# Prefix tokens of a gated linear attention layer: TensorE transposes replaced by DMA transposes from the fifth chunk on

**Trace summary.** How to read it: one execution, slowest core, us unless ns; L and a number is a source line. 1 busy time by engine, 2 the same in 40 slices (tenths; PEclk the granted TensorE clock), 3 DMA queues, 4 the chain that set the end, 5 groups by cost and what they waited for, 6 DMA issues and landing times.

```text
span 1417.8 us, 25247 instructions; the slowest of 8 cores (1407.1 to 1417.8 us)
## 1 busy us (share of the span) xinstructions
PE 1344.1 (95%) x8124; PEld 704.5 (50%) x8124; DVE 865.2 (61%) x1482; ACT 656.3 (46%) x1096; POOL 200.7 (14%) x224
## 2 busy tenths in 40 slices
PE   4999999899999999999929999999999999999999
PEld 2544444556666666666614444444444444444444
DVE  3765556278878887887724678884425425335532
ACT  1883232778778877887815545541111111111110
POOL 2110000012211221222200000101011011011011
PEclk9999999989999999999969999999999999999999
DMA  7798999435665567555473757795644844454353
GB/s 143 159 243 213 282 274 278 138 102 152 164 173 165 160 157 190 147 165 165 152 246 112 214 149 206 241 196 120 167 90 122 190 77 125 119 141 108 52 138 90
DMA packets 184017, 231.31 MB, mean 163 GB/s; under 512 B 109648, under 2 KB 128080, under 8 KB 182864
## 3 DMA queue, kind: packets, MB, share of 16 engines
q1 hardware_dynamic: 177104, 212.91, 55.1%
q0 software_dynamic: 6784, 16.78, 5.8%
HBM read 171.97 MB, written 40.89 MB: 150 GB/s over the span
## 4 chain that ended last, share of the span: by engine, by line
PE 83%; DMA 4%; ACT 4%; DVE 4%; issue 3%; POOL 0%; SPq 0%; DVEq 0%; ACTq 0%; POOLq 0%
PE ps L365 80%; PE ps L369 3%; DMA xnTb<-xnb 2%; DMA wf<-wfT 2%; ACT stg L1306 1%; DVE b_qt L882 1%; DVE STf L882 1%; ACT L1309 1%; ACT b_ok L1306 1%; DVE b_ok L879 1%; DMA qTb<-q_s 1%; ACT b_e L1306 0%; DMA stg<-wuT 0%; POOL wf L1587 0%; ACT b_QT L1306 0%
## 5 line engine op out<-in xcount | busy, mean ns | idle before, releaser
L365 PE MATMUL ps<-wgu,xnTb 128*128 128x512 fp8e4 x2048 | 448.8, 381 | 25.2 <-DMA xnTb<-xnb 25.2
L365 PEld LDWEIGHTS ps<-wgu,xnTb 128*128 128x128 bf16 x2048 | 201.4, 98 | 268.9 <-issue 31.2
L1306 ACT ACTIVATE sg<-ps,ccol 128x512 f32<-128x512 f32 x128 | 87.5, 684 | 389.7 <-PE ps L365 387.6
L879 DVE TENSOR_TENSOR gu<-ps,sg 128x512 f32<-128x512 f32 x128 | 88.1, 689 | 134.0 <-PE ps L365 117.3
L1632 POOL CAST qb<-q 128x1024 bf16<-128x1024 int8 x32 | 38.5, 1204 | 615.3 <-DVE q L874 615.3
L1306 ACT ACTIVATE stg<-stg,wsc 128x1024 f32<-128x1024 f32 x96 | 108.8, 1147 | 25.5 <-DMA stg<-wdT 24.5
L365 PE MATMUL ps<-wd,qTb 128*128 128x512 fp8e4 x512 | 112.0, 379 | 2.6 <-DMA qTb<-q_s 2.6
L882 DVE SCALAR_TENSOR_TENSOR ob<-ps,ccol,xa 128x512 f32<-128x512 f32 x32 | 24.0, 751 | 147.1 <-PE ps L365 112.4
L365 PE MATMUL ps<-wd,qTa 128*128 128x512 fp8e4 x512 | 111.8, 379 | 0.0
L954 DVE TENSOR_REDUCE part<-stg 128x1 f32<-128x1024 f32 x59 | 71.8, 1219 | 50.5 <-DMA stg<-wgT 31.1
L1129 DVE TENSOR_REDUCE ccol<-gu 128x1 f32<-128x512 f32 x128 | 87.8, 686 | 14.5 <-DVE gu L879 1.4
(11 more groups left out here) (143 smaller groups left out, 2075.2 us busy)
## 6 DMA issues: line engine op xcount, KB each, us to landing
stg<-wgT SPq DMA_DIRECT2D x64, 512.0 KB, 6.3
stg<-wuT SPq DMA_DIRECT2D x64, 512.0 KB, 5.7
stg<-wdT SPq DMA_DIRECT2D x64, 512.0 KB, 5.2
xin<-xr SPq DMA_DIRECT2D x32, 512.0 KB, 4.8
q_s<-qb SPq DMA_DIRECT2D x60, 256.0 KB, 7.3
xin<-xp SPq DMA_DIRECT2D x16, 512.0 KB, 5.7
gu_s<-stB SPq DMA_DIRECT2D x64, 128.0 KB, 5.4
at_s<-b_wo SPq DMA_DIRECT2D x32, 256.0 KB, 4.4
```

The lines of the kernel that those rows point to most:

```text
L365: return e.matmul(out=out, lhsT=lhsT, rhs=rhs, start=start, stop=stop, skip_group_check=True)
L879: return e.tensor_tensor(out=out, in0=a, in1=b, op=op)
L1306: return e.activation(out=out, in_=in_, func=func, **kw)
```

**Old kernel.**

| what | value |
|---|---|
| median of the timed runs | 1416.88 us |
| profiled execution: its time, its span | 1419.3 us, 1417.8 us |
| spans of the 8 cores | 1407.1 to 1417.8 us |
| TensorE products busy | 1344.1 us (95%) |
| VectorE, ScalarE, GpSimd busy | 865.2, 656.3, 200.7 us |
| chain that ended last: PE, DMA, ACT, DVE | 83%, 4%, 4%, 4% |
| of it, transposes on TensorE (L369) | 3% |
| prefix token load `xin<-xp`, 512 KB, x16 | 5.7 us from issue to landing (median) |

**Computes.**

```python
xn = layernorm(x)
q, k, v = silu(xn @ Wq.T), silu(xn @ Wk.T), silu(xn @ Wv.T)      # 4 heads of 256
f = log_sigmoid(xn @ Wf.T) / 8;   s = 1 - exp(f)
# scan over time: S1 = S1*exp(f) + k s^T;  ok = q S1;  qv = softmax(ok)
#                 S2 = exp(f)*S2 + s v^T;  ov = qv S2
attn = rms(silu(ov)) * g_w @ Wo.T
ffn = bitlinear(silu(bitlinear(xn, w_gate)) * bitlinear(xn, w_up), w_down)
# bitlinear: activations rounded to int8 per token, weights to {-1, 0, 1} x scale
out = x + attn + ffn
```

**Patch.** From the fifth prefix chunk on (`BY_DMA = 4`), the eight products and the copy are left out. The SyncE queue issues one DMA transpose per chunk from `xnb` to `xnTa`, right after the token load that waits for the same layer norm. The semaphores `u0` and `u1` tell its landing to those who waited for the copy or for the products. The first four chunks stay as they were.

```diff
+        BY_DMA = 4
+
+        def prefix_xT(i):
+            if i < BY_DMA:
+                return "xnT", i + 1
+            return "u%d" % (i % 2), 16 * ((i - BY_DMA) // 2 + 1)
 ...
             def a_f(i, h):
-                q.wait_ge("xnT", i + 1)
+                q.wait_ge(*prefix_xT(i))
 ...
# tensor program, loop of stage A
-                    if i + 2 < NP:
+                    if i + 2 < BY_DMA:
                         a_tr(i + 2)
 ...
             def p_apply(i):
-                q.wait_ge("xn_tr", i - 1)
+                if i - 2 < BY_DMA:
+                    q.wait_ge("xn_tr", i - 1)
+                else:
+                    q.wait_ge(*prefix_xT(i - 2))
                 ln_apply(i, p_dst(i), i % 2)
 ...
# vector program, loop of stage A
-                if i + 2 < NP:
+                if i + 2 < BY_DMA:
                     a_tc(i + 2)
 ...
# sync program
+            def prefix_transpose(i):
+                q.wait_ge("ln_out", i + 1)
+                e.dma_start(out=v3(xnTc(i), 8), in_=v3(xnb[i % 2], 8), transpose=True
+                            ).then_inc(S["u%d" % (i % 2)], 16)
 ...
                     load_x(n, ap_xr, n - NP)
+                if n - 2 >= BY_DMA:
+                    prefix_transpose(n - 2)
                 if 8 <= i < 12:
                     tile_load(i - 8)
```

More of the change, by code:

```diff
@@ L39 @@
 DMA_SIGNALS = (
-    ["x0", "x1", "t0", "t1", "a0", "a1", "y0", "y1", "z0", "z1", "gw"]
+    ["u0", "u1", "x0", "x1", "t0", "t1", "a0", "a1", "y0", "y1", "z0", "z1", "gw"]
     + ["tile%d" % i for i in range(4)] + ["store%d" % i for i in range(4)]
@@ L447, in a2_sum @@
                         q.wait_ge("a_ds", 16)
-                        q.wait_ge("xnT", 16)
+                        q.wait_ge("xnT", BY_DMA)
                     if n == NP:
@@ L913, in own_apply @@
                 if c == 0:
-                    q.wait_ge("xn_tr", 15)
+                    q.wait_ge(*prefix_xT(14))
                 else:
@@ L1348, in a2_kv @@
                     q.wait_ge("kv_ps", 2 * n + w + 1)
-                    q.wait_ge("xn_tr", 16)
+                    q.wait_ge(*prefix_xT(14))
+                    q.wait_ge(*prefix_xT(15))
                     q.wait_ge("st_sum", n - 1)
```

**After the run.** New time over old: 1.0099, so slower.

The changed kernel takes 1431.59 us (median of 4 runs); the kernel before, on the same chip, 1417.05 us. The ratio is 1.0099, 95% interval 1.0082 to 1.0116: about 14 us slower. The profiled execution took 1431.75 us; its cores span 1409.0 to 1430.2 us.

The account below looks back on a forecast made before the run. The prediction took TensorE to set the prefix loop's pace, with ScalarE's busy time limiting the gain: 5 us gained from removed products, 6 us lost waiting on DMA transposes, +1 us in sum, 1418 us, range 1410 to 1432.

Parts of the forecast that it names:

- the heaviest loss: Prefix loop: a queue delays every chunk by over 1 us and TensorE's clock falls in the gaps, 1432 us; slower: 0.35.
- the sum: Whole kernel: 5 us gained in the prefix loop and 6 us lost to transposes, +1 us, 1418 us.
- The first term: Prefix loop: twelve chunks' transposing products leave TensorE, 6 us at most; ScalarE's busy time limits the gain to about 5 us.
- The second term: Prefix loop, 80 to 100 us: five transposes on busy DMA engines, 1.2 us net TensorE waiting each, 6 us lost.
- 7 us of lead: Prefix loop: normalised tokens ready some 7 us before their gate products, so 6 us landings just fit up to about 80 us.
- The way to the other side: Prefix loop: queued tile loads, not transposes, absorb the congestion and the full gain stays, 1412 us; faster by over 0.3%: 0.24.
- the clock falling in the gaps: Prefix loop: TensorE's clock falls in gaps left by a queue delaying every chunk over 1 us; part of the 1432 us case.
- the later stages: After the prefix loop: they lose nothing, as VectorE has some 16 us to spare when the second prefix pass ends.

**Why the prediction named the right mechanism and sized both its terms wrong.**

The change put twelve transposes of prefix tokens from TensorE onto the DMA queue, and made the kernel 0.99% slower, 1417.05 to 1431.59 us. The forecast was 1418 us with a range of 1410 to 1432: minus 5 us for TensorE's freed time, plus 6 us for waiting on transposes. The measured time lies 0.4 us inside the range's upper edge, near the case that was called the heaviest loss: the range held by its allowance for that case, and with some luck, not by the sum.

*The main cause.* The transposes ask more of the DMA engines than stage A has left, and what shares these engines comes late. The busy share rose from 0.78 to 1.07 between 34 and 75 us (medians of the cores); a share above 1 means that the packets' times add up to more than the stretch. About half of the loss needs no product that waits for a transpose: twelve transposes into a buffer that nothing reads, added to the kernel before, cost 0.52% (0.25 to 0.79), because token loads landed late and the layer norm waited for them 12.3 to 18.6 us on the eight cores, in place of 4.2 to 10.9. The same twelve transfers as plain copies cost 0.09%, with an interval of -0.06 to 0.25, so it is the transposing form that is dear: 1056 packets under 512 B in place of 144, and by the share an estimate of 1.4 us of all engines in place of 0.5. Over the whole span none of this is to be seen: the packets of the hardware queue took 55.1 to 56.8% of the engines' time on the cores before and 54.4 to 57.2% after. The rest of the loss is read from the traces and not parted by a run: when the gate products read the transposes, TensorE waits for them itself, 6.1 to 14.4 us on the eight cores.

Of this form the Trainium skill, page "Advanced Engine Details and Errata", section "X-Bar Transpose (TRN2)", says that transposing DMAs are as fast as regular ones on TRN2. These runs disagree for 256 KB from SBUF to SBUF between other traffic: 1.0052 (1.0025 to 1.0079) with transposes against 1.0009 (0.9994 to 1.0025) with copies.

*The first term, about 5 us gained (twelve times 0.46 us, 5.5, taken as 5): wrong.* TensorE's removed products were read as lying on the path that sets the end, since TensorE showed no idle time, and ScalarE was put at 4.36 us for a chunk by its busy time, so that a chunk's period could fall from 4.91 to 4.45 us. But ScalarE's operations for a chunk, in order and partly dependent on each other, take about 4.6 us from start to start, and with the handover from TensorE 4.73. With no transposition at all the kernel gained 0.11%, some 1.6 us (interval 3.4 gained to 0.3 lost), in place of 5. The failed step is the bound by busy time: a share of 17.77 in 20 us was read as room, where the gaps belonged to dependent instructions and to the handover. The 4.40 us between the last two chunks of the kernel before were no measure either, since the layer norm of prefix chunks was no longer in them.

*The second term, 6 us lost: right in kind, too small.* The forecast had the landing at 6 us (7.4 measured as the median of the slowest core, 4.5 to 13.8 over all cores), called 7 us of lead just enough up to 80 us, and charged only five transposes after that, at 1.2 us each. In truth TensorE's waits for transposes began before 50 us on seven of the eight cores, the slowest core's longest was for a transpose issued at 73 us, and the token loads, which the sum left out, came late too. With the 1.6 us of the first term taken off, the cost is about 16 us, not 6. Background tile loads after 69 us make it worse: with them moved out of stage A in both kernels, the changed one began the next stage 5.0 us later than its control, in place of 10.1. By this measure they are half of it, not all.

*The way to the other side, 1412 us,* assumed that queued tile loads would absorb the congestion. They did not: the transposes came late beside them, and taking the tile loads out of stage A brought its end nearer to the control's. Another order in the queue was no way out either. With each transpose issued ahead of its token load it landed some 2 us earlier, and the kernel took 1.0118 times the time of before, since the token loads were then issued 1.3 us later and landed later, and the layer norm waited for them 20.4 to 29.6 us.

*What was right:* that the transposes would be waited for in the queue; the clock falling in the gaps, which stood only in the case of the heaviest loss (5.85 and 6.49 us for products that take 3.63, after waits of 5.51 and 4.70 us, some 5.1 us on the slowest core); and the later stages, where the two kernels drift apart by only some 3 us more (median span plus 12.9 us, of which 10.1 at the end of stage A).

*Open:* whether the many small packets alone make the transposes dear, or something else in the transposing path, was not tried; the two forms differ in both. The longer issue on SyncE's queue, which they differ in as well, is not what made the token loads late: with the unread transposes the token loads were issued within 0.09 us of the layer norm that they waited for. Why four cores had single issues of a transpose of 4.5 to 7.2 us and the other four did not stays open too.

**What to carry to other kernels.**

Before moving work from an engine to DMA, compare the DMA engines' busy share in that stretch, not over the span, with what the new transfers will hold; charge a transpose by what one was measured to take of the engines, not by its bytes, and charge what shares the engines with it as well. Before crediting time freed on the busiest engine, lay the next engine's dependent chain out from start to start: where that chain nearly fills the period, the freed time is not there to be had, and the busy share does not show it. An added transfer that nothing reads, and its twin in a cheaper form, part the cost of traffic from the cost of waiting for it.

**What the runs showed of the hardware that was not expected.**

- Twelve transposes of 256 KB, with nothing reading them, cost 0.52% of the time; twelve plain copies of the same bytes at the same place 0.09%. From 34 to 75 us the engines showed a share of 1.11 at 180 GB/s with the former, and 0.84 at 203 GB/s with the latter, each on its slowest core.
- The issue of a transpose on SyncE's queue took 1.22 us at its shortest and 7.16 us at its longest in the changed kernel, where it stands behind a token load, and 1.22 to 3.98 us where it stands ahead of it; that of a plain copy of the same size took 0.47 to 1.28 us.
- A transpose of 256 KB landed 4.5 to 13.8 us after its issue in stage A of the changed kernel; the own tokens' transposes of the same form, later in the same kernel, took 3.1 or 3.2 us (core medians).
